# A graph network's tail on one core: bias added during a pass, scale and shift folded into the weights, the self product moved beside the last gathers

## The chip, the cores and the metric
The kernel runs on one core of a Trainium2 chip. A core has TensorE (PE, matrix products, with the weight load PEld beside it), VectorE (DVE), ScalarE (ACT), GpSimd (POOL) and SyncE (SP, used here for transfers), and 16 DMA engines. The metric is the device time of one run in microseconds (us), lower is better.

## What is computed
Four graph layers over 12500 nodes of 128 features and 212500 edges sorted by destination (each node has an edge to itself). The kernel is one program; the change is in the end of the third layer and in the fourth:

```python
def bn(h, g, be):                                   # over the nodes
    return (h - h.mean(0)) * rsqrt(h.var(0) + EPS) * g + be
# third layer, its end
h = relu(bn(conv(h, W2, b2), g2, be2))
x = x + (h @ Wf + bf)
# fourth layer
h  = maximum(layernorm(x), 0)
hn = layernorm(h) * gamma + beta                    # over the 128 features
h_neigh = segment_sum(hn[src], dst) / maximum(deg, 1)
x = x + (hn @ W_self + h_neigh @ W_neigh + b)
```

## The kernel before
All values are float32. The nodes are 98 tiles of 128 rows (NT), handled in 14 groups of 7 (NG, GRP; a group is GW = 896 columns). `xs` holds x, `hs` the normed rows, `F` the sums over neighbours; `xs` and `hs` have the node on the partition, `F` has the feature on the partition, so that a tile of F can be the stationary side of a product as it stands. `W[0]` to `W[3]` and `bias_b[0]` are 128 by 128 tiles for weights and rows spread over the partitions; `bcol` holds single columns. The program is a row of blocks; within one the engines run their own lists, tied by semaphores, and all meet at its end.

**The pass** (`aggregate`, line 752) runs three times in the third and fourth layer. The edges are 1664 pieces of 128. POOL gathers the 128 source rows of a piece from the table `tab` in DRAM into one of 16 buffers (L771); a half is 8 pieces, and POOL starts a half when the one two before it has been used up. PE clears a PSUM bank (L786) and adds the four products of a quad of pieces with their one-hot matrices (L794), 416 quads in all, in six banks. VectorE makes the one-hots of a half (L734) and adds a quad's 512 columns to F (L818). Banks 0 to 5 turn, bank 6 is free, bank 7 holds the column numbers. ScalarE does nothing, and SP loads what the next stage needs (`loading`, L760).

**The Wf stage** (L2018 to L2051): ScalarE makes the normed, rectified group from F into `hT` (L2023), PE makes for each tile a product of a row of ones with the bias row (L2034, contraction over one row) and on top of it the product with Wf (L2035) into one of two buffers `psB`, VectorE adds the group to `xs` (L2044) and makes the row statistics of the group before (L506).

**The norm stages**: `layer_norm` with `next_stats` does the first norm: six short VectorE operations over 98 columns and a root on ScalarE (`mean_and_rstd`, L517 to L527), then ScalarE norms and rectifies tile by tile (L535) while VectorE takes the statistics of the results (L562). The next block does the same for the second norm (L535 again), VectorE multiplies by gamma and adds beta (L2075, L2077), and SP stores each group to `tab` (L2086). POOL clears F at the start of that block (L2059).

**The last stage** (L2096 on), after the last pass, in loops of 7 turns of two groups: ScalarE copies the group of `hs` (L2123) and of F (L2125) into `wk`, PE transposes the first (L2105), ScalarE copies that back (L2127), PE multiplies by W_self (L2111) and the copy of F by W_neigh (L2113), VectorE multiplies by 1/degree (L2138) and adds three times (L2139, L2142, L2144), SP stores the group (L2150).

## Time and profile before

| | |
|---|---|
| time, three runs | 16407.03, 16416.16, 16435.8 us; median 16416.16 |
| the profiled execution's own time | 16408.69 us |
| its span | 16406.9 us, 144880 instructions |
| busy | PE 7513.4 us (46%), weight load 5911.8 (36%), DVE 6627.4 (40%), ACT 1609.5 (10%), POOL 11502.5 (70%) |
| mean granted clock of PE | 0.61 of full speed |
| DMA | 994.05 MB, 61 GB/s over the span |

The profile is that of one execution, and all times in the rows are counted from its span's start. A line such as L771 is that of the kernel's text. The clock has two levels, 0.50 (1.2 GHz) and 1.00 (2.4 GHz); a value between is a mean over a stretch. One fp32 product of 128 by 128 appears as two records, a transpose as one. The profile's own list of the costliest lines has the gathers (L771) on top of the three passes. Busy shares say little here, since the stages have different bounds; the stretches of time below separate them.

### The profile page before, as it was taken

How to read it: one execution, taken by the hardware profiler on the slowest of the kernel's cores; microseconds unless marked ns; L12 is line 12 of the kernel's file. 1: busy time of each engine (PE TensorE's matmuls, PEld its weight loads, DVE VectorE, ACT ScalarE, POOL GpSimd, SP SyncE). 2: the span in 40 equal slices, each digit the busy share in tenths (PEclk: the TensorE clock that was granted, in tenths of full speed). 3: DMA queues.
4: the chain of work that ended last, by engine and by line, in shares of the span. 5: the costliest groups of instructions: out<-in, count | busy, mean ns of one | idle time of the engine just before them, and what ended most of it. 6: DMA issues, size and time to landing. Idle time of an engine off the chain costs nothing. (4 is left out here: it accounts for less than half of the span.)

```text
span 16406.9 us, 144880 instructions
## 1 busy us (share of the span) xinstructions
PE 7513.4 (46%) x37416; PEld 5911.8 (36%) x37416; DVE 6627.4 (40%) x14348; ACT 1609.5 (10%) x4051; POOL 11502.5 (70%) x12116
## 2 busy tenths in 40 slices
PE   1233332333334322137777755555555555555555
PEld 1232232232222111027777743333333333333334
DVE  5555553555555433335555442222322222322223
ACT  3000000000001100013333310000000000200000
POOL 4677774777775777777777727777677777277775
PEclk6566665666665555569999975555555555555555
DMA  5322224222221121124444432222222222122222
GB/s 144 77 63 63 64 62 56 54 54 54 54 54 36 23 37 34 14 52 105 105 105 105 101 73 53 53 53 53 59 53 53 53 53 53 32 53 53 53 53 56
DMA packets 1321172, 994.05 MB, mean 61 GB/s; under 512 B 749050, under 2 KB 1145430, under 8 KB 1318748
## 3 DMA queue, kind: packets, MB, share of 16 engines
q0 software_dynamic: 387456, 692.11, 17.9%
q1 hardware_dynamic: 716340, 277.55, 7.2%
q10 hardware_dynamic: 216904, 18.85, 1.0%
q8 instruction: 205, 3.36, 0.1%
q14 instruction: 267, 2.19, 0.0%
HBM read 868.63 MB, written 132.38 MB: 61 GB/s over the span
## 5 line engine op out<-in xcount | busy, mean ns | idle before, releaser
L771 POOL DMA_INDIRECT wk<-tab,srcT x4992 | 4709.8, 943 | 1876.2 <-issue 1520.1
L794 PE MATMUL PS<-wk 128*128 128x128 f32 x9984 | 2589.9, 441 | 2988.4 <-DMA wk<-tab,srcT 2988.4
L942 POOL DMA_INDIRECT hs<-tab_g,srcT x3328 | 3143.7, 945 | 1053.9 <-issue 1005.0
L794 PEld LDWEIGHTS PS<-wk 128*128 128x128 f32 x9984 | 2222.1, 327 | 3620.4 <-DMA wk<-tab,srcT 3619.6
L818 DVE TENSOR_TENSOR F<-F,PS 128x512 f32 x1248 | 859.2, 688 | 4684.9 <-PE PS L794 4684.9
L1757 POOL DMA_INDIRECT wk<-tab,hs x1776 | 1690.6, 952 | 577.6 <-issue 538.9
L1684 POOL DMA_INDIRECT rec_d<-hs x1664 | 1611.5, 968 | 540.9 <-issue 506.3
L990 PE MATMUL PS<-wk,hs 128*128 128x128 f32 x6656 | 1265.4, 368 | 686.8 <-DVE hs L1019 658.2
L990 PEld LDWEIGHTS PS<-wk,hs 128*128 128x128 f32 x6656 | 1179.0, 274 | 775.2 <-issue 722.7
L1034 DVE TENSOR_TENSOR F<-F,PS 128x126 f32 x3328 | 950.5, 286 | 662.1 <-ACT hs L931 191.4
L1671 PE MATMUL PS<-hs 128*128 128x448 bf16 x416 | 228.2, 548 | 1460.0 <-DVE hs L1566 1460.0
L786 PE MATMUL PS<-wk 1*128 1x512 bf16 x1248 | 751.4, 602 | 112.1 <-DVE wk L734 112.1
L734 DVE TENSOR_TENSOR wk<-PS,locT 128x1024 f32<-128x1024 f32 x624 | 759.2, 1217 | 0.1
L974 PE MATMUL PS<-ident,wk 128*128 128x128 f32 (+1 forms) x104 | 45.2, 434 | 1535.3 <-ACT wk L921 1535.3
L1671 PEld LDWEIGHTS PS<-hs 128*128 128x128 bf16 x416 | 43.2, 104 | 1711.9 <-DVE hs L1566 1711.9
L1788 DVE TENSOR_TENSOR hs<-PS,wts 128x512 f32<-128x512 f32 x444 | 307.2, 692 | 786.1 <-PE PS L1840 671.2
L1825 PE MATMUL PS<-wk,hs 128*128 128x128 f32 x3552 | 621.0, 277 | 0.0
L1798 DVE TENSOR_TENSOR F<-F,PS 128x112 f32 x1776 | 481.6, 271 | 336.5 <-PE PS L1848 161.5
L974 PEld LDWEIGHTS PS<-ident,wk 128*128 128x128 f32 (+1 forms) x104 | 14.7, 142 | 1562.1 <-ACT wk L921 1562.1
L1833 PE MATMUL PS<-ident,hs 128*128 128x128 f32 x1776 | 292.1, 287 | 602.1 <-DVE hs L1807 602.1
L1825 PEld LDWEIGHTS PS<-wk,hs 128*128 128x128 f32 x3552 | 542.3, 193 | 0.0
L1019 DVE TENSOR_TENSOR hs<-hs,PS 128x1024 f32<-128x1024 f32 x416 | 496.1, 1213 | 66.6 <-PE PS L979 66.6
(372 smaller groups left out, 9902.9 us busy)
## 6 DMA issues: line engine op xcount, KB each, us to landing
hs<-tab_b SPq DMA_DIRECT2D x1776, 56.0 KB
wk<-tab,srcT POOLq DMA_INDIRECT x4992, 2.5
hs<-tab_g,srcT POOLq DMA_INDIRECT x3328
wk<-tab,hs POOLq DMA_INDIRECT x1776
rec_d<-hs POOLq DMA_INDIRECT x1664, 2.1
tab<-wk SPq DMA_DIRECT2D x42, 448.0 KB
rec_d<-F SPq DMA_DIRECT2D x1, 15984.0 KB, 49.2
hs<-rec_d SPq DMA_DIRECT2D x444, 36.0 KB
```

The lines of the kernel that those rows point to most:

```text
L734: return v.tensor_tensor(dst, iota_ps[:, 0:w].unsqueeze(1).broadcast_to([P, HALF, w]), loc.unsqueeze(2).broadcast_to([P, HALF, w]), ALU.is ...
L771: pool.indirect_dma_start(gbuf[k % (2 * HALF)], None, table, bass.IndirectOffsetOnAxis(srcT[:, k:k + 1], 0))\
L786: pe.matmul(bank(g % NBK), zeros[:, 0:P], zeros, start=True, stop=False, skip_group_check=True)
L794: last = pe.matmul(to, gbuf[j], onehot[j], start=False, stop=u == QUAD - 1, skip_group_check=True)
L818: v.tensor_tensor(cols, cols, bank(g % NBK), ALU.add).then_inc(added.sem, 1)
L942: pool.indirect_dma_start(gt[n % 2][:, j, :], None, table, bass.IndirectOffsetOnAxis(srcT[:, n * BT + j:n * BT + j + 1], 0))\
L990: last = pe.matmul(tile_of(in_bank(g), u), gt[s][:, j, 0:D], onehot[j % (2 * HALF)], start=True, stop=True)
L1019: v.tensor_tensor(g4, g4, w4.unsqueeze(3).broadcast_to([P, HALF, heads, D // heads]), ALU.mult)\
L1034: v.tensor_tensor(cols, cols, in_bank(k // QUAD)[:, c + 1:c + P - 1], ALU.add).then_inc(added.sem, 1)
L1684: pool.indirect_dma_start(rec_d, bass.IndirectOffsetOnAxis(slot_i[r][:, j:j + 1], 0), tile_of(rec[r], j, RW), None).then_inc(scattered[r]. ...
L1757: pool.indirect_dma_start(tile_of(b_rows[s], u), None, tab, bass.IndirectOffsetOnAxis(comb[s].bitcast(I32)[:, c:c + 1], 0))\
L1825: last = pe.matmul(z, tile_of(a_win[s], u), tile_of(combT[d], u), start=False, stop=True)
```

## The change
Four things change, all in the tail.
- The bias `bf` is no longer multiplied in by one-row products in the Wf stage. During the second of the three passes a new `dve_beside` puts it into PSUM bank 6 (`bias_ps`) and adds it to `xs`, a group at every 16th quad.
- The second norm no longer applies gamma and beta. `hn @ W` is `z @ (gamma * W) + beta @ W`, with z the normed rows, and the sum over neighbours, divided by the degree, keeps beta as it is; so during the last pass VectorE scales W_self and W_neigh by gamma, and PE makes one bias row, beta @ W_self + beta @ W_neigh + b, which VectorE adds to `xs` group by group. In the second norm ScalarE does 8 groups and VectorE 6 (`on_dve`). POOL clears F in the first norm's block, after ScalarE's first group.
- The product of a node's own rows is made during the last pass, in 25 chunks of up to 4 tiles from quad 72 on, one every 12 quads: PE transposes the chunk of `hs` into bank 6, ScalarE copies it to `wk`, four quads later PE multiplies by W_self, four later VectorE adds to `xs`.
- The last stage has per tile one product of F with W_neigh, and one VectorE operation: the product times 1/degree plus `xs`. It has four PSUM buffers and no loop.

```diff
-        def mean_and_rstd(v, act_done):
+        def mean_and_rstd(v, act_done, stats_here=True):
...
-            v.wait_ge(dve_s.sem, dve_s.after(NT))
+            if stats_here:
+                v.wait_ge(dve_s.sem, dve_s.after(NT))
...
-        def aggregate(table, loading=()):
+        def aggregate(table, loading=(), pe_beside=None, dve_beside=None, act_program=None):
...
+                        if pe_beside is not None:
+                            pe_beside(pe, g)
+                if act_program is not None:
+                    block.scalar(act_program)
...
+                        if dve_beside is not None:
+                            dve_beside(v, g)
...
-        aggregate(tab, loading=columns("2") + [(W[0], t["L2_gnn_Wf"]), (bias_b[0], row(t["L2_gnn_bf"]).broadcast_to([P, D])),
-                                               (W[2], row(t["L3_gnn_gamma"]).broadcast_to([P, D])),
-                                               (W[3], row(t["L3_gnn_beta"]).broadcast_to([P, D]))])
+        extra_ps = bank(6)
+        bias_ps = bank(6, P)
+        def add_bias(v, g):
+            if g == 16:
+                v.wait_ge(loads.sem, loads.after(16 * 5))
+                linker(v)(v.tensor_copy(bias_ps, bias_b[0]))
+            if g >= 32 and g % 16 == 0 and g // 16 - 2 < NG:
+                xg = group(xs[:, (g // 16 - 2) * GW:(g // 16 - 1) * GW])
+                v.tensor_tensor(xg, xg, every(bias_ps), ALU.add)
+        aggregate(tab, loading=columns("2") + [(W[0], t["L2_gnn_Wf"]), (bias_b[0], row(t["L2_gnn_bf"]).broadcast_to([P, D]))],
+                  dve_beside=add_bias)
...
-                pe.wait_ge(dve_b.sem, dve_b.after(1))
                 for q in range(NG):
                     b = q % 2
                     pe.wait_ge(dve_a.sem, dve_a.after(q - 1))
                     pe.wait_ge(brought.sem, brought.after(q + 1))
                     for j in range(GRP):
-                        pe.matmul(tile_of(psB[b], j), ones_row, bias_b[0][0:1, :], start=True, stop=False)
-                        last = pe.matmul(tile_of(psB[b], j), tile_of(hT[b], j), W[0], start=False, stop=True)
+                        last = pe.matmul(tile_of(psB[b], j), tile_of(hT[b], j), W[0], start=True, stop=True)
                     last.then_inc(pe_a.sem, 1)
...
-                v.memset(ones_row, 1.0).then_inc(dve_b.sem, 1)
...
-        layer_norm(xs, hs, have_stats=True, next_stats=True)
         with nc.Block() as block:
             @block.gpsimd
             def _(pool):
+                pool.wait_ge(act_c.sem, act_c.after(1))
...
-                    norm_on_act(act, hs, hs, q, ACT.Identity, act_c)
+                    norm_on_act(act, xs, hs, q, ACT.Relu, act_c)
             @block.vector
             def _(v):
                 mean_and_rstd(v, act_a)
                 for q in range(NG):
+                    v.wait_ge(act_c.sem, act_c.after(q + 1))
+                    for j in range(GRP):
+                        c = q * GRP + j
+                        v.bn_stats(st6[:, c * 6:c * 6 + 6], hs[:, c * D:(c + 1) * D]).then_inc(dve_c.sem, 1)
+        dve_s.passed(NT); dve_b.passed(2); dve_c.passed(NT); act_a.passed(1); act_c.passed(NG)
+        with nc.Block() as block:
+            on_dve = [q for q in range(NG) if q % 5 in (1, 3)]
+            @block.scalar
+            def _(act):
+                act.wait_ge(dve_b.sem, dve_b.after(1))
+                act.activation(rstd[:, :], rstd[:, :], ACT.Sqrt).then_inc(act_a.sem, 1)
+                act.wait_ge(dve_b.sem, dve_b.after(2))
+                for q in range(NG):
+                    if q not in on_dve:
+                        norm_on_act(act, hs, hs, q, ACT.Identity, act_c)
+            @block.vector
+            def _(v):
+                mean_and_rstd(v, act_a, stats_here=False)
+                for n, q in enumerate(on_dve):
                     hg = group(hs[:, q * GW:(q + 1) * GW])
-                    v.wait_ge(act_c.sem, act_c.after(q + 1))
-                    v.tensor_tensor(hg, hg, every(W[2]), ALU.mult).then_inc(dve_a.sem, 1)
-                    v.wait_ge(dve_a.sem, dve_a.after(q + 1))
-                    v.tensor_tensor(hg, hg, every(W[3]), ALU.add).then_inc(dve_c.sem, 1)
+                    m3, r3 = (a[:, q * GRP:(q + 1) * GRP].unsqueeze(2).broadcast_to([P, GRP, D]) for a in (mean, rstd))
+                    v.tensor_tensor(hg, hg, m3, ALU.subtract).then_inc(dve_a.sem, 1)
+                    v.wait_ge(dve_a.sem, dve_a.after(n + 1))
+                    v.tensor_tensor(hg, hg, r3, ALU.mult).then_inc(dve_c.sem, 1)
             @block.sync
             def _(sp):
-                for dst, src in ((W[0], t["L3_gnn_W_self"]), (W[1], t["L3_gnn_W_neigh"]),
-                                 (bias_b[0], row(t["L3_gnn_b"]).broadcast_to([P, D]))):
-                    sp.dma_start(dst, src).then_inc(stores.sem, 16)
                 for q in range(NG):
-                    sp.wait_ge(dve_c.sem, dve_c.after(q + 1))
+                    if q in on_dve:
+                        sp.wait_ge(dve_c.sem, dve_c.after(on_dve.index(q) + 1))
+                    else:
+                        sp.wait_ge(act_c.sem, act_c.after(q + 1 - len([o for o in on_dve if o < q])))
                     sp.dma_start(rows_of(tab, q), group(hs[:, q * GW:(q + 1) * GW])).then_inc(stores.sem, 16)
-                sp.wait_ge(stores.sem, stores.after(16 * (NG + 3)))
-        dve_s.passed(NT); dve_b.passed(2); act_a.passed(1); act_c.passed(NG)
-        dve_a.passed(NG)
-        dve_c.passed(NG)
-        stores.passed(16 * (NG + 3))
-        aggregate(tab)
+        gamma, beta = bcol[:, 0:1], bcol[:, 1:2]
+        some_hT = wk[:, 36 * P:40 * P]
+        beta_w = wk[:, 40 * P:41 * P]
+        ones_w = wk[0:1, 41 * P:42 * P]
+        NCH, CH0, CHS = (NT + QUAD - 1) // QUAD, 72, 12
+        tiles_in = lambda c: range(c * QUAD, min(NT, (c + 1) * QUAD))
+        own_cols = lambda a, c: a[:, c * QUAD * P:min(NT, (c + 1) * QUAD) * P]
+        step_of = lambda g, at: (g - CH0 - at) // CHS if g >= CH0 + at and (g - CH0 - at) % CHS == 0 and (g - CH0 - at) // CHS < NCH else None
+        def own_rows_pe(pe, g):
+            if g == 24:
+                pe.wait_ge(dve_b.sem, dve_b.after(1))
+                pe.matmul(bias_ps, beta_w, W[0], start=True, stop=False)
+                pe.matmul(bias_ps, beta_w, W[1], start=False, stop=False)
+                pe.matmul(bias_ps, ones_w, bias_b[0][0:1, :], start=False, stop=True).then_inc(pe_c.sem, 1)
+            c = step_of(g, 0)
+            if c is not None:
+                pe.wait_ge(dve_a.sem, dve_a.after(NG + c))
+                for u, i in enumerate(tiles_in(c)):
+                    last = pe.transpose(tile_of(extra_ps, u), hs[:, i * P:(i + 1) * P], ident[:, :])
+                last.then_inc(pe_a.sem, 1)
+            c = step_of(g, 4)
+            if c is not None:
+                pe.wait_ge(dve_b.sem, dve_b.after(3))
+                pe.wait_ge(act_a.sem, act_a.after(c + 1))
+                for u, i in enumerate(tiles_in(c)):
+                    last = pe.matmul(tile_of(extra_ps, u), tile_of(some_hT, u), W[0], start=True, stop=True)
+                last.then_inc(pe_b.sem, 1)
+        def own_rows_act(act):
+            for c in range(NCH):
+                act.wait_ge(pe_a.sem, pe_a.after(c + 1))
+                act.wait_ge(pe_b.sem, pe_b.after(c))
+                act.copy(some_hT[:, 0:len(tiles_in(c)) * P], extra_ps[:, 0:len(tiles_in(c)) * P]).then_inc(act_a.sem, 1)
+        def own_rows_dve(v, g):
+            if g == 20:
+                v.wait_ge(loads.sem, loads.after(16 * 5))
+                v.memset(ones_w, 1.0)
+                linker(v)(v.tensor_copy(beta_w, beta.broadcast_to([P, P])))
+                v.nop().then_inc(dve_b.sem, 1)
+            if g == 28:
+                v.wait_ge(pe_c.sem, pe_c.after(1))
+                for w in W[0:2]:
+                    v.tensor_scalar(w, w, gamma, None, ALU.mult).then_inc(dve_b.sem, 1)
+            if g >= 30 and g % 3 == 0 and g // 3 - 10 < NG:
+                q = g // 3 - 10
+                xg = group(xs[:, q * GW:(q + 1) * GW])
+                v.tensor_tensor(xg, xg, every(bias_ps), ALU.add).then_inc(dve_a.sem, 1)
+            c = step_of(g, 8)
+            if c is not None:
+                v.wait_ge(pe_b.sem, pe_b.after(c + 1))
+                xc = own_cols(xs, c)
+                v.wait_ge(dve_a.sem, dve_a.after(NG))
+                v.tensor_tensor(xc, xc, extra_ps[:, 0:len(tiles_in(c)) * P], ALU.add).then_inc(dve_a.sem, 1)
+        aggregate(tab, loading=[(W[0], t["L3_gnn_W_self"]), (W[1], t["L3_gnn_W_neigh"]),
+                                (bias_b[0], row(t["L3_gnn_b"]).broadcast_to([P, D])),
+                                (gamma, colv(t["L3_gnn_gamma"])), (beta, colv(t["L3_gnn_beta"]))],
+                  pe_beside=own_rows_pe, dve_beside=own_rows_dve, act_program=own_rows_act)
+        pe_a.passed(NCH); pe_b.passed(NCH); pe_c.passed(1); act_a.passed(NCH); dve_a.passed(NG + NCH); dve_b.passed(3)
...
+        made = [PS[:, b * 1024:b * 1024 + GW] for b in range(4)]
...
+                for q in range(NG):
+                    pe.wait_ge(dve_a.sem, dve_a.after(q - 3))
+                    for j in range(GRP):
+                        c = q * GRP + j
+                        last = pe.matmul(tile_of(made[q % 4], j), F[:, c * P:(c + 1) * P], W[1], start=True, stop=True)
+                    last.then_inc(pe_a.sem, 1)
...
+                for q in range(NG):
+                    v.wait_ge(pe_a.sem, pe_a.after(q + 1))
+                    for j in range(GRP):
+                        c = q * GRP + j
+                        xj = xs[:, c * P:(c + 1) * P]
+                        last = v.scalar_tensor_tensor(xj, tile_of(made[q % 4], j), rdeg[:, c:c + 1], xj, ALU.mult, ALU.add)
+                    last.then_inc(dve_a.sem, 1)
...
```

**The order, place 1: PE at the Wf stage.** Before, from the start of the stage (waits in brackets):

```order
L2026 UNCONDITIONAL_BRANCH [waits barrier_Pool_Activation_PE_DVE_SP_release]
L2034 MATMUL PS<-wts,wk 128x128 [waits brought,dve_a,dve_b]
L2035 MATMUL PS<-wts,wk 128x128
L2034 MATMUL PS<-wts,wk 128x128
L2035 MATMUL PS<-wts,wk 128x128
```

After:

```order
L2045 UNCONDITIONAL_BRANCH [waits barrier_Pool_Activation_PE_DVE_SP_release]
L2052 MATMUL PS<-wts,wk 128x128 [waits brought,dve_a]
L2052 MATMUL PS<-wts,wk 128x128 x6
L2052 MATMUL PS<-wts,wk 128x128 [waits brought,dve_a]
L2052 MATMUL PS<-wts,wk 128x128 x6
```

The one-row products (L2034) are out from between the others, so that a group is seven equal products behind one wait.

**Place 2: PE in the last pass, at a quad with a chunk.** Before, a quad and the start of the next:

```order
L786 MATMUL PS<-wk 128x512 [waits added]
L794 MATMUL PS<-wk 128x128 [waits onehot_ready,gathered0]
L794 ISA
L794 MATMUL PS<-wk 128x128
L794 ISA
L794 MATMUL PS<-wk 128x128
L794 ISA
L794 MATMUL PS<-wk 128x128
L786 MATMUL PS<-wk 128x512 [waits added]
L794 MATMUL PS<-wk 128x128 [waits gathered1]
```

After, the quad that has the own product's matmuls:

```order
L787 MATMUL PS<-wk 128x512 [waits added]
L795 MATMUL PS<-wk 128x128 [waits onehot_ready,gathered0]
L795 ISA
L795 MATMUL PS<-wk 128x128
L795 ISA
L795 MATMUL PS<-wk 128x128
L795 ISA
L795 MATMUL PS<-wk 128x128
L2157 MATMUL PS<-wts,wk 128x128 [waits act_a,dve_b]
L2157 MATMUL PS<-wts,wk 128x128 x3
L787 MATMUL PS<-wk 128x512 [waits added]
L795 MATMUL PS<-wk 128x128 [waits gathered1]
```

Four products with a wait for ScalarE's copy now stand between a quad's last product and the clearing of the next quad's bank; four quads earlier it is four transposes (L2150) with a wait for VectorE.

**Place 3: VectorE in the last stage.** Before, one group (the loop's register work left in):

```order
L2138 ISA [waits pe_b]
L2138 TENSOR_TENSOR F<-PS,rdeg 128x896
L2139 REGISTER_ALU
L2139 TENSOR_TENSOR xs<-xs,PS 128x896
L2140 REGISTER_ALU
L2141 REGISTER_ALU [waits dve_a]
L2142 TENSOR_TENSOR xs<-xs,F 128x896 [waits dve_c]
L2143 ISA
L2144 TENSOR_TENSOR xs<-xs,wts 128x896 [waits dve_b]
```

After, the last two groups:

```order
L2214 SCALAR_TENSOR_TENSOR xs<-PS,rdeg,xs 128x128 x6
L2214 SCALAR_TENSOR_TENSOR xs<-PS,rdeg,xs 128x128 [waits pe_a]
L2214 SCALAR_TENSOR_TENSOR xs<-PS,rdeg,xs 128x128 x6
L2197 UNCONDITIONAL_BRANCH
```

Four operations of 896 columns became seven of 128, with one wait a group instead of four.

## Rows read from the trace of the kernel before

**Rows 1.** Stretches: us, busy us of each engine, PEclk granted, DMA share, GB/s

```profile
13987.00:14129.00 142.00, 141.07 (x391) 97.35 (x391) 30.47 (x97) 15.45 (x14) 0.00 (x0) 0.50 0.00 0
...
14189.80:14227.80 38.00, 0.00 (x0) 0.00 (x0) 28.41 (x27) 37.95 (x98) 0.00 (x0) 0.50 0.50 145
...
16319.80:16406.90 87.10, 61.53 (x490) 57.92 (x490) 59.76 (x56) 36.31 (x42) 0.00 (x0) 0.93 0.25 74
...
11840.00:11860.00 20.00, 20.00 (x178) 19.70 (x177) 17.35 (x17) 9.74 (x9) 0.00 (x0) 1.00 0.66 199
```

**Rows 2.** The same view, first to last gather of each pass

```profile
9707.20:11784.00 2076.80, 1080.92 (x3727) 777.88 (x3727) 520.82 (x622) 0.00 (x0) 1566.15 (x1660) 0.50 0.21 56
11869.38:13946.10 2076.72, 1083.64 (x3736) 779.74 (x3736) 521.47 (x623) 0.00 (x0) 1569.90 (x1664) 0.50 0.20 53
14234.04:16310.90 2076.86, 1083.52 (x3736) 779.62 (x3736) 521.52 (x623) 0.00 (x0) 1570.00 (x1664) 0.50 0.20 53
```

**Rows 3.** Line L771, all gathers: duration ns min/median/max; idle before, times

```profile
L771 POOL DMA_INDIRECT wk<-tab,srcT x4992: 940/944/961, 9707.2 to 16309.9; - x200
...
  PE PS L794: 5.1, 1
```

**Rows 4.** Timeline (start us, us, engine, line) within the second pass

```profile
13923.90 0.94 POOL L771 DMA_INDIRECT wk<-tab,srcT  x1 [0.30 <-issue]
...
13924.95 0.69 DVE L818 TENSOR_TENSOR F<-F,PS 128x512 f32 x1 [3.17 <-PE PS L794]
...
13927.71 2.07 PE L794 MATMUL PS<-wk 128*128 128x128 f32 x8 [2.36 <-DMA wk<-tab,srcT]
```

**Rows 5.** Groups by line, then timeline, Wf stage

```profile
L2023 ACT ACTIVATE wk<-F,bcol 128x896 f32<-128x896 f32 x14 | 15.8, 1135 | 109.7 <-PE PS L2035 108.2 <-PEq L1967 1.4
...
13987.93 0.76 PE L2034 MATMUL PS<-wts,wk 1*128 1x128 f32 x2 [37.19 <-ACT wk L2023]
...
14129.85 1.09 DVE L2044 TENSOR_TENSOR xs<-xs,PS 128x896 f32<-128x896 f32 x1 [7.68 <-PE PS L2035]
14130.86 2.80 DVE L506 BATCH_NORM_STATS2 st<-xs 128x6 f32<-128x128 f32 x14
```

**Rows 6.** Timeline, projection after the first pass

```profile
11830.49 4.88 PE L627 MATMUL PS<-wts,wk 128*128 128x128 f32 x28 [37.09 <-ACT wk L662]
11833.84 1.09 DVE L679 TENSOR_TENSOR wk<-PS,dinv 128x896 f32<-128x896 f32 x1 [4.82 <-PE PS L627]
...
11835.97 1.73 PE L627 MATMUL PS<-wts,wk 128*128 128x128 f32 x14
```

**Rows 7.** Line L521; then timeline, norm stages

```profile
L521 DVE TENSOR_SCALAR rstd<-rstd x4: 211/214/9860, 235.6 to 14178.1; 128x98 f32<-128x98 f32 x4
...
14142.73 1.45 DVE L562 BATCH_NORM_STATS2 st<-hs 128x6 f32<-128x128 f32 x7 [1.25 <-ACT hs L535]
...
14176.89 10.98 POOL L2059 MEMSET F<- 128x13056 f32 x1 [230.84 <-POOLq L544]
...
14189.80 37.95 ACT L535 ACTIVATE hs<-hs,nmr,rstd 128x128 f32<-128x128 f32 x98 [1.19 <-DVEq L528]
...
14233.51 0.27 DVE L805 MEMSET wk<- 1x256 uint32 x1 [3.51 <-PEq L2056]
```

**Rows 8.** Timeline, last stage

```profile
16320.94 1.75 PE L2105 MATMUL PS<-ident,wk 128*128 128x128 f32 x7 [5.43 <-ACT wk L2123]
...
16323.85 3.06 PEld L2111 LDWEIGHTS PS<-wts,wk 128*128 128x128 f32 x14 [1.56 <-issue]
...
16402.28 1.09 DVE L2144 TENSOR_TENSOR xs<-xs,wts 128x896 f32 x1
```

**Rows 9.** Timeline in an earlier layer; then ScalarE copies by line and form

```profile
5114.01 1.90 DVE L1589 SCALAR_TENSOR_TENSOR xs<-PS,sm,xs 128x128 f32<-128x128 f32 x7
5115.94 1.45 DVE L506 BATCH_NORM_STATS2 st<-xs 128x6 f32<-128x128 f32 x7
...
L1860 ACT COPY wk<-PS 128x512 f32<-128x512 f32 x444 | 260.4, 586 | 1312.5 <-PE PS L1833 1312.5
```

56 lines of the change are left out of this document (9 added, 47 removed).

## The prediction

> **What bounds the kernel now.** I read the stages of the tail first (a table of busy times by stretch), then the gathers, then the order of work in time inside each stage that the edit touches. The tail has three kinds of stage. A *pass* is 1664 indirect gathers, and the three passes take 2076.80, 2076.72 and 2076.86 us from first to last gather [rows 2], although the first carries a 6.4 MB load beside it and the second seven small ones. POOL issues a gather each 1.25 us: 0.94 us busy and 0.30 us of issue [rows 4]; in 4992 gathers it waited for PE once, 5.1 us [rows 3]. So a pass is as long as its gathers are. Between the passes other engines set the pace. The Wf stage is bound by PE: 141.07 us busy in 142 at a granted clock of 0.50, the 1.2 GHz level [rows 1]. The norm stages are bound by ScalarE, and the last stage by a ring PE, ScalarE, PE, with PE 61.53 us and VectorE 59.76 us busy in 87.1 [rows 1]. Of the 16406.9 us span only these stretches can shrink: the edit's gain lies in about 280 us of it.
>
> **Wf stage: 98 one-row matmuls go.** Now each tile has a bias matmul with one contraction row ahead of the real one. First matmul at 13987.93, last add to xs at 14129.85, then 2.80 us of row statistics, done 14133.66 [rows 5]. Without the bias matmuls three engines feed each other per group of 7 tiles. ScalarE needs 1.14 us [rows 5]. VectorE needs 1.01 us for the add (from its start to the first statistics) plus half of 2.80, 2.41 us, say 2.45 with its wait [rows 5]. PE needs 7 matmuls: the same shape right after a pass, in the projection, took 4.88 us for two groups with the first result ready for VectorE 3.35 us after the start; later groups take 1.73 us there [rows 6]. So PE is slow for one group and then faster than VectorE, which becomes the bound: first add at 13987.93 + 3.35 = 13991.28; 1.10 us for it, since no statistics stand behind it; 12 further steps of 2.45 us to the last add, 14021.8; then 3.8 us as now (14129.85 to 14133.66): 14025.6. **Saved 108.1 us.** If PE stayed at 1.2 GHz it would need 3.06 us a group (14 records of weight loads in the last stage's first group [rows 8]), more than VectorE's 2.45: 14 x 3.06 = 42.8, end 14034.8, 9.2 us less saved. The trace shows both behaviours: the projection's PE came to speed within two groups and then worked at 1.73 us a group, while this stage stayed at 0.50 through 141 us of busy PE [rows 1, 6]. I take the fast one, since the projection has exactly the matmuls that will be left, and the one-row ones are what sets this stage apart.
>
> The Trainium skill, page "TensorE: Matmul & The Clock Gate", Part 1, says that sustained activity releases the throttle; by that rule this stage should have been at full clock today. The trace disagrees here (0.50 through the stage), so I don't rest the forecast on it; by the rule the sum stays as above, and by the row of this stage alone it would be the 9.2 us less.
>
> The bias is added instead in the pass before, 14 VectorE adds with the bias row in PSUM, one per 16 quads; an add of this shape is 1.09 us [rows 5]. In a pass VectorE is idle more than 3 us before every quad's add (3.17 us before this one of 0.69 [rows 4]; a quad is 5 us), so these cost nothing; bare they would be 15.3 us.
>
> **The norm stages.** The first is ScalarE's 98 activations, unchanged. Between the two a rstd operation of 98 columns took 9.86 us where it takes 0.21 elsewhere, exactly while POOL cleared F (10.98 us from 14176.89) [rows 7]. The clear moves into the first norm, behind ScalarE's first group, and nobody waits for F until the pass. **Saved 9.65 us.** Beside the clear there now run row statistics; if these were held up for all 10.98 us, they have 1.25 us of idle time in each group of 2.70 us [rows 7] and catch up in 9 of the 13 groups left, so at worst 1 to 2 us.
>
> The Trainium skill, page "SBUF — State Buffer", section "Who interferes with whom", has the shared port of GpSimd and VectorE as an exclusive lock which a one-input operation outside the two-port modes doesn't need. The 9.86 us row agrees with the lock; that statistics don't need it is shown by no row here, and it would make those 1 to 2 us zero.
>
> In the second norm ScalarE keeps 8 groups of 14; a group is 37.95/14 = 2.71 us [rows 7], so 21.7 us instead of 37.95. VectorE takes six groups at 2 x 1.09 plus waits, 13.3 us beside it, and drops gamma and beta. Now ScalarE ends at 14227.75, two VectorE operations and the store follow, and the pass's first VectorE instruction is at 14233.51 [rows 7], 5.8 us behind. After, two stores are issued together behind ScalarE's last group. A store is 448 KB; the stage moves 145 GB/s at a DMA share of 0.50, so 290 at full, 1.6 us a store [rows 1]; all 14 are 22.1 us, just under the time they have, 2.7 + 22.1 + about 2. So the tail is 3.5 (one store and the change of stage) + 1.6 + 0.4 issue + some queueing, again 5.8. **Saved 16.3 us**, 1.5 either way.
>
> **The pass: the self product beside the gathers.** At quad 72 and each 12 after, 25 times, PE gets four transposes and, four quads on, four matmuls. Cold transposes are 1.75 us for 7, so 1.0 for four; four matmuls are 8 records, at the pass's clock 2.08 us [rows 4, 8]. PE is idle for 2.36 us in each quad before the next gathered rows land [rows 4]. Either fits. If it did not, there is a second cover: the last gather of the quad that PE finished at 13929.78 was issued at 13923.90 [rows 4], its buffers are needed 9 gathers x 1.248 = 11.2 us after that, so the ring of 16 buffers has 5.3 us to spare. PE's waits there are for ScalarE's copy (0.59 us for this shape [rows 9], and four quads, 20 us, to do it) and for VectorE's add, four quads back. VectorE's 14 + 25 adds lie in idle time like the ones above. The five loads stand at the head of the pass, as others do in the first two. **Cost 0.** With all cover gone: PE 25 x 3.1 = 77 us, VectorE 14 x 1.09 + 25 x 0.69 = 32.5 us.
>
> **The last stage.** Now 16319.8 to 16406.9, 87.1 us, some 5.3 us a group in the steady part. After, a group is 7 PE matmuls straight from F and 7 VectorE operations (product times 1/degree plus xs) of 128 columns, three inputs, one in PSUM. Just this form stands in L1589: 7 in 1.90 us, the next operation 1.93 us after the first [rows 9]. PE at full clock does a group in 1.73 us [rows 6], below 1.90, and has four output buffers; stores need 1.6. VectorE bounds: the pass ends so that the stage starts at 16319.8 as now [rows 1]; first group cold, + 3.35 [rows 6] + 0.1 = 16323.3; 14 x 1.90 = 26.6; then 3.5 us as now from the last add (16403.37) to the end of the span [rows 8]: 16353.4. **Saved 53.5 us.** With PE cold throughout, 14 x 3.06 + 0.3 + 1.9 + 3.5 = 48.5, 15.0 us less.
>
> **Sum.** 108.1 + 9.65 + 16.3 + 53.5 = 187.5 us off the profiled execution's 16408.69, 16221. The median of the three runs shown is 7.5 us above that execution, so 16228.
>
> **Rivals.**
> *PE stays at 1.2 GHz in one or both stages.* For it: the 141 us at 0.50, and that VectorE now paces PE (1.7 us busy of 2.45). Against it: the projection, PE 1.73 of about 2.4 us a group plus transposes, and the last stage at 0.93 [rows 1, 6]. 9 to 24 us less saved: 16237 to 16252.
> *The side work shows in the pass.* The gathers' rhythm is broken by PE's or VectorE's extra work. Against it: three equal passes with unequal company. Price up to 77 us, 16305; half is likelier, 16265.
> *Stores bound the ends.* The highest rate at which the trace shows such stores over a stretch is 199 GB/s, in the projection, at a share of 0.66 [rows 1]. If that were all, a store would be 2.3 us: 14 of them 32.3 us against 26.6 in the last stage, and 2.7 + 32.3 + 2 = 37 against 27.5 in the norm, 15 us less saved: 16243. Against it: the share leaves a third of the engines' time free.
> *Slower than before.* PE executes in order, and 50 new blocks now wait in its queue for ScalarE and VectorE ahead of the next quad. Each costs nothing until it holds PE for more than 5.3 us beyond its idle time; to eat 187 us, each must hold it 187/50 = 3.7 us more, 9 us in all, twice a chunk. That would give 16420 and more. The copy waited for is 0.59 us and was asked for 20 us before; very unlikely.
> *The change doesn't do what it says:* the emitted order has the one-row matmuls gone and 56 activations for 98, so this has no chance worth naming.
>
> **How the numbers follow.** Forecast 0.74; cold PE 0.12; stores 0.06; side work 0.06; slower 0.02. The range takes in, on the low side, the run spread (lowest of before 9 us under its median), 1.5 us of the norm's tail, and about 4 us for VectorE's groups overlapping as the 14 statistics do (2.80 for two sevens of 1.45 [rows 5, 7], 0.1 us at each of 27 seams and waits): 16213. Above, cold PE in both stages and some of the stores' price: 16262. About 0.2% (33 us) is what a measurement of this kernel can tell from no change; all cases but the last are beyond it. Faster 0.97, same 0.01, slower 0.02.
>
> **What would show it.** The Wf stage about 38 us from first matmul to last statistics, clock 1.00 after the first two groups; no long rstd operation; second norm with ScalarE busy 21.7 us; the last pass still 2077 us from first to last gather, with PE busier by about 77 us; the last stage 34 us, VectorE without gaps. The forecast is wrong if the last pass is longer than 2080 us, if either stage shows 0.50 throughout, or if VectorE's gaps in the last stage wait for PE.

## The result and the profile after

| | before | after |
|---|---|---|
| time, median (lowest to highest) | 16412.28 us (16407.03 to 16435.8) | 16220.34 us (16217.2 to 16221.78), 4 runs |
| ratio | | 0.9882, 95% interval 0.9867 to 0.9896 |
| span of the profiled execution | 16406.9 us | 16218.8 us |
| mean granted clock of PE | 0.61 | 0.616 |

The page of the changed kernel begins so (busy us, share of the span, instructions):

```profile
span 16218.8 us, 144257 instructions
PE 7472.1 (46%) x37226; PEld 5868.0 (36%) x37226; DVE 6606.0 (41%) x14431; ACT 1567.2 (10%) x3992; POOL 11504.3 (71%) x12116
```

The busy times moved by 44 us at most, the span by 188.1 us. So the place of the work moved, not its amount, and only a view by stretches can show where. Of the changed kernel, in the columns of [rows 1] (stretch, its length, busy us of PE, weight load, VectorE, ScalarE and POOL, granted clock, DMA share, GB/s): the first, second and later part of the Wf stage, the two norms, the pass, the last stage.

```profile
13987.00:13991.00 4.00, 3.81 (x18) 3.84 (x19) 0.44 (x1) 1.51 (x3) 0.00 (x0) 0.50 0.01 4
13991.00:13995.00 4.00, 4.00 (x28) 4.00 (x28) 2.07 (x5) 1.83 (x2) 0.00 (x0) 0.71 0.00 0
13995.00:14020.00 25.00, 19.85 (x155) 17.77 (x153) 25.00 (x87) 11.34 (x10) 0.00 (x0) 1.00 0.00 1
14029.00:14067.00 38.00, 0.00 (x0) 0.00 (x0) 18.96 (x92) 37.80 (x98) 10.98 (x1) 0.50 0.00 0
14072.00:14099.50 27.50, 0.00 (x0) 0.00 (x0) 12.72 (x13) 21.55 (x56) 0.00 (x0) 0.50 0.82 234
14105.10:16185.00 2079.90, 1125.90 (x4043) 827.52 (x4043) 549.47 (x665) 14.41 (x25) 1565.97 (x1660) 0.51 0.19 53
16185.00:16218.80 33.80, 24.97 (x196) 24.81 (x196) 25.50 (x98) 0.00 (x0) 0.00 (x0) 0.85 0.66 191
```

Where [rows 1] had PE busy for 141.07 of 142 us at 0.50, it is now at 0.50 for 4 us, at 0.71 on average for the next 4, and at 1.00 in the 25 us after them; and VectorE is the one without a gap (25.00 of 25). ScalarE's second norm has 56 activations instead of 98. The last stage is 33.3 us instead of 87.

The timeline of the changed kernel at the start of the Wf stage (start, us, engine, line, operation, count, idle time before it and who ended it):

```profile
13987.19 9.39 PE L2052 MATMUL PS<-wts,wk 128*128 128x128 f32 x56 [37.20 <-ACT wk L2042]
13990.56 1.09 DVE L2060 TENSOR_TENSOR xs<-xs,PS 128x896 f32<-128x896 f32 x1 [4.93 <-PE PS L2052]
13993.57 1.09 DVE L2060 TENSOR_TENSOR xs<-xs,PS 128x896 f32<-128x896 f32 x1 [1.93 <-PE PS L2052]
...
14021.76 1.07 DVE L2060 TENSOR_TENSOR xs<-xs,PS 128x896 f32<-128x896 f32 x1
```

VectorE waits for PE twice, at the first two groups, and then adds a group every 2.35 us (13993.57 to 14021.76 in 12 steps). In [rows 5] it waited 7.68 us for PE before the last add.

The same view in the norm stages:

```profile
14031.91 1.45 DVE L2091 BATCH_NORM_STATS2 st<-hs 128x6 f32<-128x128 f32 x7 [2.93 <-ACT hs L536]
14031.94 10.98 POOL L2074 MEMSET F<- 128x13056 f32 x1 [86.62 <-ACT hs L536]
...
14069.83 0.21 DVE L522 TENSOR_SCALAR rstd<-rstd 128x98 f32<-128x98 f32 x1
...
14071.90 21.65 ACT L536 ACTIVATE hs<-hs,nmr,rstd 128x128 f32<-128x128 f32 x56 [1.19 <-DVEq L529]
...
14074.73 20.01 SPq L2122 DMA_DIRECT2D tab<-hs  x14
...
14099.40 0.27 DVE L811 MEMSET wk<- 1x256 uint32 x1 [14.58 <-PEq L2093]
```

The clear of F is as long as in [rows 7], 10.98 us, but now statistics run beside it, at their usual 1.45 us for seven, and the operation that took 9.86 us takes 0.21. ScalarE ends at 14093.55, yet the pass's first VectorE instruction is at 14099.40: 5.85 us.

And in the last stage, in place of [rows 8]:

```profile
16185.48 24.97 PE L2204 MATMUL PS<-wts,F 128*128 128x128 f32 x196 [4.15 <-PEq L757]
16188.84 1.90 DVE L2214 SCALAR_TENSOR_TENSOR xs<-PS,rdeg,xs 128x128 f32<-128x128 f32 x7 [6.70 <-PE PS L2204]
16190.77 23.15 SPq L2221 DMA_DIRECT2D out_dram<-xs  x13
16191.73 23.60 DVE L2214 SCALAR_TENSOR_TENSOR xs<-PS,rdeg,xs 128x128 f32<-128x128 f32 x91 [0.98 <-PE PS L2204]
```

Thirteen groups in one run of 23.60 us without a gap: VectorE sets the pace, and PE ends 5 us before it (16210.45 and 16215.33).

**By stage.** The table gives for each kernel the us between the same points of the timelines: Wf from PE's first product to the first operation of the following `mean_and_rstd`; norm 1 from there to that of the second one; rstd 2 from there to ScalarE's first activation of the second norm; norm 2 to the pass's first copy on VectorE; the pass to the first operation of the last stage (before: ScalarE's first copy; after: PE's first product; f3: PE's first transpose); and the last stage to the end of the span. "Tail" is their sum. Executions differ by up to 29 us in where the Wf stage begins (13983.8 to 14013.0): five of those below (e1, f2, e5, e6, f1) have gathers of 947 ns in the median instead of 944 and passes 4 us longer, whatever their edit, so the experiments are read by stage. Ahead of the Wf stage the edit touches only the second pass, with the 14 bias adds in it and two small loads fewer. From the first to the start of the last gather that pass takes 2075.73 us before, 2075.87 after, and 2075.85 in e2, which has no such adds: they cost nothing, as forecast. All gathers of the kernel after, as in [rows 3]; those of e6_own_x8 are 941/947/963:

```profile
L772 POOL DMA_INDIRECT wk<-tab,srcT x4992: 938/944/961, 9706.0 to 16175.7; - x200
```

| kernel | Wf | norm 1 | rstd 2 | norm 2 | pass | last | tail | run, us |
|---|---|---|---|---|---|---|---|---|
| before | 146.05 | 42.95 | 12.87 | 43.91 | 2086.16 | 87.03 | 2418.97 | 16412.28 |
| after | 38.67 | 42.82 | 3.22 | 27.70 | 2085.88 | 33.32 | 2231.61 | 16220.34 |
| e1_one_row | **146.04** | 42.97 | 3.22 | 27.69 | 2089.98 | 32.24 | 2342.14 | 16350.36 |
| e2_full_row | **49.75** | 42.97 | 3.21 | 27.69 | 2085.90 | 33.17 | 2242.69 | 16229.98 |
| f2_half_one_row | **96.73** | 42.82 | 3.21 | 27.69 | 2090.08 | 32.85 | 2293.38 | 16302.32 |
| e3_clear_late | 37.84 | 42.82 | **12.86** | 27.73 | 2085.90 | 33.15 | 2240.30 | 16227.55 |
| e4_norm_on_act | 37.41 | 42.82 | 3.21 | **41.49** | 2086.04 | 32.58 | 2243.55 | 16234.12 |
| e8_split_norms | 37.74 | **32.15** | 3.21 | **27.72** | 2085.99 | 33.00 | 2219.81 | 16208.16 |
| e5_own_x4 | 38.63 | 42.82 | 3.21 | 27.70 | **2089.97** | 33.06 | 2235.39 | 16250.18 |
| e6_own_x8 | 38.51 | 42.82 | 3.22 | 27.71 | **2090.00** | 32.95 | 2235.21 | 16246.72 |
| f1_own_x16 | 38.40 | 42.83 | 3.22 | 27.70 | **2207.58** | 32.31 | 2352.04 | 16364.77 |
| e7_wide | 37.18 | 42.82 | 3.22 | 27.70 | 2085.98 | **36.72** | 2233.62 | 16220.31 |
| f3_self_late | 37.42 | 42.82 | 3.22 | 27.71 | **2085.93** | **63.39** | 2260.49 | 16246.16 |
| f4_best | 37.22 | **32.14** | 3.22 | 27.69 | 2085.85 | **32.14** | 2218.26 | 16207.12 |

Bold is what an edit touches. The unedited stages give the spread: Wf 37.2 to 38.7, last 32.2 to 33.3, the norms 0.15 at most, the pass 2085.9 to 2086.0 or, with the slower gathers, 2090.0 to 2090.1. f3 takes work out of the pass, and the pass is no shorter for it. The stages are those of one execution each; in the last column before, after, e8 and f4 have medians of four runs, the others one execution.

### The profile page after: what moved, and what is told of

The parts are those of the page before. It is cut to its first block and busy times, and to the rows that moved or that the text cites. A ratio compares the mean times of both kernels' runs of the same rounds, so it can differ in the third digit from the quotient of the medians.

```text
span 16218.8 us, 144257 instructions
## 1 busy us (share of the span) xinstructions
PE 7472.1 (46%) x37226; PEld 5868.0 (36%) x37226; DVE 6606.0 (41%) x14431; ACT 1567.2 (10%) x3992; POOL 11504.3 (71%) x12116
## 5 line engine op out<-in xcount | busy, mean ns | idle before, releaser
L1832 PE MATMUL PS<-ident,wk 128*128 128x128 f32 x1776 | 499.3, 281 | 123.1 <-DMA wk<-tab,hs 93.3
```

The lines of the kernel that those rows point to most:

```text
L1832: pe.matmul(z, tile_of(b_rows[s], u), ident[:, :], is_transpose=True, start=True, stop=False)
```

## Experiments: what held PE at half clock

Each edit is to the kernel after. The question is whether the Wf stage lost its 107 us to the number of products or to their kind. "..." stands for lines left out.

**e1_one_row** takes the bias back into the Wf stage as one-row products, and out of the pass.

```diff
...
-                        last = pe.matmul(tile_of(psB[b], j), tile_of(hT[b], j), W[0], start=True, stop=True)
+                        pe.matmul(tile_of(psB[b], j), ones_row, bias_b[0][0:1, :], start=True, stop=False)
+                        last = pe.matmul(tile_of(psB[b], j), tile_of(hT[b], j), W[0], start=False, stop=True)
...
```

> The changed kernel with the Wf bias back as 98 products over one row, and no bias add in the pass; all else as changed. Theory (the one-row products hold PE at 1.2 GHz and cost the whole gain of the stage): stage 145.7 us long again at granted clock 0.50, run time 16220 + 107 = 16327. Rival (the clock hung on something else in the old kernel, such as what ran before): clock rises as it did without them, 196 records more at full speed, stage about 14 x 3.6 + 5 = 55 us, 16237.

The stretch of its Wf stage, columns as above:

```profile
14006.00:14147.00 141.00, 140.64 (x389) 97.15 (x390) 30.46 (x97) 14.85 (x14) 0.00 (x0) 0.50 0.00 1
```

The stage takes 146.04 us, with the clock at 0.50: the row of [rows 1] again. So the rest of the change has nothing to do with this stage's time. The run was expected at 16327 and took 16350: it is one of the executions with the slower gathers.

**e2_full_row** has just as many products and no bias adds in the pass either, but the bias product contracts over 128 rows: a tile filled with 1/128 times the bias row spread over all partitions.

```diff
...
-                        last = pe.matmul(tile_of(psB[b], j), tile_of(hT[b], j), W[0], start=True, stop=True)
+                        pe.matmul(tile_of(psB[b], j), W[2], bias_b[0], start=True, stop=False)
+                        last = pe.matmul(tile_of(psB[b], j), tile_of(hT[b], j), W[0], start=False, stop=True)
...
```

> As the run with the one-row products, but the bias product has 128 rows: a tile of 1/128 against the bias row on all partitions. As many products, the same result. Theory (the one-row shape, not the number of products, keeps PE at 1.2 GHz): the clock reaches 1.00 within two groups, 28 records a group in about 3.4 us, stage 14 x 3.4 + 8 = 56 us, 16238. Rival (twice the products in alternation is what holds it, or the clock stays low in any case): 0.50 throughout, 2 x 3.06 us a group, stage 90 us, 16272.

```profile
13986.00:13990.00 4.00, 4.00 (x27) 4.00 (x25) 0.00 (x0) 0.39 (x1) 0.00 (x0) 0.66 0.01 4
13990.00:13994.00 4.00, 4.00 (x38) 4.00 (x37) 1.46 (x2) 1.58 (x2) 0.00 (x0) 1.00 0.00 0
13994.00:14030.00 36.00, 36.00 (x325) 36.00 (x324) 28.55 (x95) 12.04 (x11) 0.00 (x0) 1.00 0.01 1
```

The same count of products, PE's records without a gap as in e1, and the clock is 1.00 from 4 us on. The stage takes 49.75 us, 11 more than after and 96 less than e1. So of the 107.4 us that the edit saved here only 11 were the doubled number of products (PE needs 3.12 us a group then, more than VectorE's 2.35). The other 96 were their kind; the next run shows that this is not the clock alone.

**f2_half_one_row** asks whether one-row products can also bring a fast PE down: full rows in groups 0 to 6, one row in 7 to 13.

```diff
...
+                        if q < NG // 2:
+                            pe.matmul(tile_of(psB[b], j), W[2], bias_b[0], start=True, stop=False)
+                        else:
+                            pe.matmul(tile_of(psB[b], j), ones_row, bias_b[0][0:1, :], start=True, stop=False)
...
```

> The Wf stage with a bias product for every tile: of 128 rows in groups 0 to 6, of one row in groups 7 to 13. It separates a clock that one-row products fail to raise from one that they bring down. Theory (the alternation with one-row products brings it down): 1.00 in the first half, 3.2 us a group; 0.50 soon after group 7 begins, 10.1 us a group; stage 24 + 71 = 97 us. Rival (once up it stays up as long as PE is busy): 1.00 to the end, stage about 60 us or less.

```profile
14022.00:14030.00 8.00, 8.00 (x74) 8.00 (x73) 5.98 (x18) 3.29 (x3) 0.00 (x0) 1.00 0.00 0
14030.00:14060.00 30.00, 30.00 (x107) 21.39 (x105) 9.98 (x34) 4.65 (x5) 0.00 (x0) 0.62 0.00 1
14060.00:14085.00 25.00, 25.00 (x70) 17.24 (x70) 6.21 (x23) 2.27 (x2) 0.00 (x0) 0.50 0.00 1
```

PE's products in the timeline show two things apart. L2056 is the product with Wf, L2053 the bias product over 128 rows, L2055 the one over one row:

```profile
14009.39 0.63 PE L2056 MATMUL PS<-wts,wk 128*128 128x128 f32 x2
14009.82 0.63 PE L2053 MATMUL PS<-wts 128*128 128x128 f32 x2
...
14031.46 0.39 PE L2053 MATMUL PS<-wts 128*128 128x128 f32 x2
14031.68 0.39 PE L2056 MATMUL PS<-wts,wk 128*128 128x128 f32 x2
14032.00 0.48 PE L2055 MATMUL PS<-wts,wk 1*128 1x128 f32 x2
14032.41 0.49 PE L2056 MATMUL PS<-wts,wk 128*128 128x128 f32 x2
...
14036.57 0.49 PE L2056 MATMUL PS<-wts,wk 128*128 128x128 f32 x2
14036.99 0.79 PE L2055 MATMUL PS<-wts,wk 1*128 1x128 f32 x2
14037.71 0.80 PE L2056 MATMUL PS<-wts,wk 128*128 128x128 f32 x2
```

First, the alternation is slow at either clock. At 1.00 the products start 0.223 us apart with full rows (14 of them in 3.12 us) and 0.416 us apart as soon as every second one has a single row (12 in 4.99 us, from 14032.00 to 14036.99), while the clock is still 1.00. At 0.50 it is 0.43 us (14009.39 to 14009.82) against 0.72 (14036.99 to 14037.71). Second, by 14036.99 the clock has fallen from 1.00 to 0.50. A group of 14 products takes 3.12 us at 1.00 with full rows, 5.8 with the alternation at 1.00, and 10.13 with it at 0.50. By these rows the 96 us between e1 and e2 are an estimated 38 for the slower pace of the alternation (14 x 2.7) and 60 for the clock (14 x 4.3); e2's own start at 0.50 takes the rest back.

PE's matmul records had no gap when its clock fell (30.00 of 30, 25.00 of 25), so that it was busy by the profile did not keep it fast. The weight loads did have gaps (17.24 of 25 us, against 8.00 of 8 with full rows). Whether the single row itself or the slower pace behind it brings the clock down was not separated. In the kernel after, PE's records have gaps too (19.85 of 25 us), and the clock is 1.00 all the same. The Trainium skill, page "TensorE: Matmul & The Clock Gate", Part 1, says that sustained activity releases the throttle; for products over 128 rows the runs agree (after and e2), for a stream in which every second one has a single row they don't, if activity is what the profile counts as busy (e1, f2, before), and the measurement decides.

## Experiments: the norm stages

**e3_clear_late** puts the clear of F back where it was, at the start of the second norm's block.

```diff
-                pool.wait_ge(act_c.sem, act_c.after(1))
-                pool.memset(F[:, :], 0.0)
...
+            @block.gpsimd
+            def _(pool):
+                pool.memset(F[:, :], 0.0)
```

> The changed kernel with the clearing of F back at the head of the second norm. Theory (the clear holds up the one rstd operation that stands beside it): that operation is 9.86 us again, run time 16220 + 9.65 = 16230. Rival (that operation is slow for its own reasons, or the old place of the clear mattered only with the old loads beside it): 0.21 us, 16220.

Its line L522 (durations in ns: min, median, max):

```profile
L522 DVE TENSOR_SCALAR rstd<-rstd x4: 211/214/9854, 235.0 to 14067.2; 128x98 f32<-128x98 f32 x4
```

The 9.65 us are back in full, in rstd 2 and nowhere else. That the clear held up no statistics in the kernel after is in its timeline above: 1.45 us for seven, as without it.

**e4_norm_on_act** gives ScalarE all 14 groups of the second norm.

```diff
-            on_dve = [q for q in range(NG) if q % 5 in (1, 3)]
+            on_dve = []
```

> The changed kernel with all 14 groups of the second norm on ScalarE. Theory (ScalarE sets the length of this block, stores follow close): ScalarE 37.9 us instead of 21.65, tail shorter by one store queued behind, 16220 + 15 = 16235. Rival (the 14 stores are the bound, 22 to 32 us): 5 to 10 us only, 16227.

The stage takes 41.49 us, 13.8 more than after, although ScalarE worked 16.1 us longer (37.78 for 21.65). The missing 2.3 us are in the tail: here the next stage begins 3.7 us behind ScalarE's end, in the kernel after 6.05. Something else was late there.

**e8_split_norms** goes the other way, VectorE taking 7 of the 14 groups of the second norm, and 4 of the first, where it now also subtracts the mean and does the maximum and the product with rstd in one operation.

```diff
...
+        first_dve = (1, 5, 8, 11)
...
+                        v.scalar_tensor_tensor(hg, hg, 0.0, r3, ALU.max, ALU.mult).then_inc(dve_a.sem, 1)
...
-            on_dve = [q for q in range(NG) if q % 5 in (1, 3)]
+            on_dve = [q for q in range(NG) if q % 2]
```

> The changed kernel with VectorE taking 4 of the 14 groups of the first norm as well, and 7 instead of 6 in the second. Theory (ScalarE bounds both norm blocks): first norm 10 x 2.70 = 27.0 us of ScalarE, VectorE 4 x 2.2 + 14 x 1.37 = 28 us, so 28 to 29 us instead of 37.8, 9 us less; second 18.9 of ScalarE instead of 21.65, but 14 stores need 22.1 at full rate, so 1 us less; 16210 in all. Rival (VectorE gets in its own way, since it waits for ScalarE's groups in order): no gain in the first norm, 16219.

In the second norm ScalarE was done 2.7 us earlier (18.95 us), and the stage took 27.72 for 27.70: nothing. The stretches of that stage, first of the kernel after:

```profile
14071.90:14076.00 4.10, 0.00 (x0) 0.00 (x0) 3.97 (x4) 4.10 (x11) 0.00 (x0) 0.50 0.08 23
14076.00:14080.00 4.00, 0.00 (x0) 0.00 (x0) 3.93 (x5) 4.00 (x12) 0.00 (x0) 0.50 1.01 283
...
14092.00:14096.00 4.00, 0.00 (x0) 0.00 (x0) 0.00 (x0) 1.55 (x5) 0.00 (x0) 0.50 0.99 280
```

and then of e8:

```profile
14063.00:14067.00 4.00, 0.00 (x0) 0.00 (x0) 3.93 (x5) 4.00 (x11) 0.00 (x0) 0.50 1.01 285
...
14079.00:14083.00 4.00, 0.00 (x0) 0.00 (x0) 0.00 (x0) 0.00 (x0) 0.00 (x0) 0.50 1.01 284
```

The DMA engines are full from the first store to the last, also in four microseconds in which no engine computes. 14 stores of 448 KB at 283 GB/s are 22.7 us; with 2.8 us to the first one, 2.2 of the 27.7 are left behind the last. The stores bound this stage, and a division of the norm between engines that leaves the first store where it is can't shorten it. In the first norm, which stores nothing, the same edit gave 10.7 us (9 were expected), which is the 4 groups of 2.70 us that ScalarE no longer does. Time of e8: 16208.16 us (16204.25 to 16210.59, 4 runs), ratio to before 0.9879 (0.9862 to 0.9895).

## Experiments: the cover in the pass

The forecast put the own product's price at nothing, with PE's idle time (2.36 us a quad) and the spare 5.3 us of the gather ring as cover. Three kernels repeat each chunk's product, with the same result, to find the cover's size.

**e5_own_x4** makes it four times.

```diff
-                for u, i in enumerate(tiles_in(c)):
-                    last = pe.matmul(tile_of(extra_ps, u), tile_of(some_hT, u), W[0], start=True, stop=True)
+                for _ in range(4):
+                    for u, i in enumerate(tiles_in(c)):
+                        last = pe.matmul(tile_of(extra_ps, u), tile_of(some_hT, u), W[0], start=True, stop=True)
```

> The changed kernel with each chunk's own product in the last pass made four times over (the same result is written again): blocks of 16 products in place of 4, 7.1 us of PE work at 1.2 GHz. Theory (two covers: 2.36 us of PE idle time per quad, and behind it 5.3 us of the ring of 16 gather buffers): the quad after is late by 4.8 us and nobody sees it, 16220. Rival (only the idle time covers): 25 x 4.8 = 119 us more, 16339.

**e6_own_x8** makes it eight times:

```diff
+                for _ in range(8):
```

> The same with each chunk's own product made eight times over, 14.3 us of PE work at 1.2 GHz. Theory (covers of 2.36 + 5.3 us): 6.6 us too long each time, 25 x 6.6 = 165 us more, 16385, POOL waiting for PE 25 times; if PE comes to full clock within the block, the block is nearer 10 us and the cost 25 x 2 to 4 = 50 to 100 us. Rival (only the idle time covers): 25 x 11.9 = 298 us, 16518. If nothing in the pass binds but POOL: 16220.

**f1_own_x16** makes it sixteen times:

```diff
+                for _ in range(16):
```

> Each chunk's own product in the last pass made sixteen times over. In the run with eight, the block of 64 records took 8.85 us since PE reached full clock inside it, the quad after was 5 us late, and POOL waited 7 times, 6.0 us in all. Theory (cover of 2.36 + 5.3 = 7.7 us, and one quad's product at full clock to come): 128 records take about 17.3 us, so the quads of the next half are done some 8 to 9 us too late for POOL, 25 times: the pass 200 to 225 us longer, 2290 to 2310 us instead of 2085.9. Rival (what PE is late it makes up, so that POOL loses only part): 50 to 100 us.

The passes are 2089.97 (e5), 2090.00 (e6) and 2207.58 us (f1). Those of e1 and f2, with gathers of 947 ns too and a single product, are 2089.98 and 2090.08. So 4 and 8 times cost nothing, and 16 times cost 117.6 us, 4.9 us for each of the 24 full chunks (the last chunk has two tiles). The theory of two covers of 7.7 us in all missed twice: it gave 50 to 165 us for e6 and 200 to 225 for f1. PE in e6 and then in f1, at one of the blocks:

```profile
14508.70 2.08 PE L795 MATMUL PS<-wk 128*128 128x128 f32 x8 [2.34 <-DMA wk<-tab,srcT]
14510.57 8.85 PE L2158 MATMUL PS<-wts,wk 128*128 128x128 f32 x64
...
14519.67 1.16 PE L795 MATMUL PS<-wk 128*128 128x128 f32 x8
```

```profile
14511.75 15.93 PE L2158 MATMUL PS<-wts,wk 128*128 128x128 f32 x128
```

POOL's waits for PE in the pass of f1 (us in total, times, longest):

```profile
POOL wk L772 <- PE PS L795: 124.4, 24, 6.0
```

A block of 8.85 us costs nothing, though it is near the edge: six of POOL's gathers in that pass start on PE's release, none later than its usual 0.3 us of issue. One of 15.93 us makes POOL wait for PE once a full chunk. 15.93 less the 4.9 lost gives a cover of some 11 us (an estimate), where the forecast's rows gave 2.36 + 5.3 = 7.7. The rows of e6 show where more may come from: inside the block the clock rises (0.50 to 14513, 1.00 from 14515), and the late quads are then done in 1.16 us instead of 2.08 and follow each other without waiting, so PE catches up while the ring still holds. That this makes up the whole difference of 3 us was not measured apart. In the kernel after, POOL waited for PE once in 4992 gathers, 5.5 us, as before [rows 3].

## Experiments: the last stage

**e7_wide** does the VectorE work in two operations of 896 columns a group instead of seven fused ones of 128.

```diff
...
-                        last = v.scalar_tensor_tensor(xj, tile_of(made[q % 4], j), rdeg[:, c:c + 1], xj, ALU.mult, ALU.add)
...
+                    v.tensor_tensor(group(fg), group(made[q % 4]), r3, ALU.mult).then_inc(dve_c.sem, 1)
...
+                    v.tensor_tensor(xg, xg, fg, ALU.add).then_inc(dve_a.sem, 1)
```

> The changed kernel with the last stage's seven three-input operations of 128 columns replaced by two of 896 (product times 1/degree, then plus xs). Theory (VectorE sets the pace and is the only thing that moves): 2 x 1.01 to 1.09 and a wait for the first result instead of 1.89 us a group, 2.2 us, 14 x 0.3 = 4 us more, 16224. Rival (PE at 1.65 us a group or the stores at 1.6 are the real bound): within 1 us of 16220.

The stage takes 36.72 us, 3.4 more than after (4 were expected). A group is 2.13 us of VectorE instead of 23.60/13 = 1.815. The run's time (16220.31) doesn't show it; the stages before happened to be shorter. One execution's total can't carry a difference of 3 us, the stage can.

**f3_self_late** takes the own product out of the pass and back into the last stage: transposes, ScalarE's copy, product with W_self, one more add, with two output buffers for four.

```diff
...
+                    for j in range(GRP):
+                        last = pe.transpose(tile_of(turned_ps, j), hs[:, q * GW + j * P:q * GW + (j + 1) * P], ident[:, :])
...
+                        last = pe.matmul(tile_of(own_ps, j), tile_of(hT[q % 2], j), W[0], start=True, stop=True)
...
+                    v.tensor_tensor(xg, xg, own_ps, ALU.add).then_inc(dve_c.sem, 1)
```

> The changed kernel with the product of the node's own rows back in the last stage (transposes, ScalarE's copy, products with W_self, one VectorE add of 896 columns a group), all else as changed: one product of F straight from F, the seven three-input operations, bias in the pass. Theory (of the 53.7 us of the last stage, moving the own rows out was the larger part, since with them PE and ScalarE form a ring again): PE 0.93 + 1.73 + 1.73 = 4.4 us a group, VectorE 1.02 + 1.9 = 2.9; stage 14 x 4.4 + 9 = 71 us instead of 33.3. Rival (the gain came from VectorE's four wide operations becoming seven small ones and from the copies dropped): 14 x 3.0 + 7 = 49 us.

PE in its steady part:

```profile
16202.57 0.93 PE L2204 MATMUL PS<-ident,hs 128*128 128x128 f32 x7
16203.34 1.73 PE L2209 MATMUL PS<-wts,F 128*128 128x128 f32 x14
16204.90 1.73 PE L2214 MATMUL PS<-wts,wk 128*128 128x128 f32 x14
16206.46 0.93 PE L2204 MATMUL PS<-ident,hs 128*128 128x128 f32 x7
```

The stage takes 63.39 us, 30.1 more than after and 23.6 less than before. Both forecasts missed: 71 had added up PE's records, 0.93 + 1.73 + 1.73 = 4.4 us a group, and 49 was VectorE's work alone. The rows show PE without a gap: 0.77, 1.56 and 1.56 us from start to start, 3.89 us a group. So over half of this stage's 53.7 us came from taking the own rows out of it, and it was worth it since it took PE out of the bound's place. The other 23.6 us came from the rest (F straight as an operand, one VectorE pass over a group for several, bias out). Of that part no run took more apart than e7, whose two wide operations for seven fused ones are 3.4 us.

**f4_best** takes e8's split of the first norm (the second norm stays as in the kernel after) and one more: 4 of the 14 groups of the last stage are multiplied by 1/degree on ScalarE, VectorE only adds.

```diff
...
+            on_act = [q for q in range(NG) if q % 3 == 2]
...
+                        last = act.activation(wk[:, n * GW + j * P:n * GW + (j + 1) * P], tile_of(made[q % 4], j), ACT.Identity,
+                                              scale=rdeg[:, c:c + 1])
...
+                        v.tensor_tensor(xg, xg, wk[:, n * GW:(n + 1) * GW], ALU.add).then_inc(dve_a.sem, 1)
```

> The changed kernel with the first norm split as in the earlier run (4 of 14 groups on VectorE), the second as changed, and in the last stage 4 of 14 groups scaled by ScalarE (7 activations of 128 columns) so that VectorE only adds them, 1.02 instead of 1.89 us. Theory (the last stage is bound by VectorE, and the stores at a DMA share of 0.88 come next): first norm 32.2 us again; last stage loses 4 x 0.87 = 3.5 us of VectorE but 14 stores at 1.55 us leave 2 to 3: 30.5 to 31.5 us. Run time 16220 - 10.7 - 2.5 = 16207. Rival (ScalarE's group of 2.7 us comes late in a stage that consumes one in 1.9): last stage 33 us or more, 16210.

16207.12 us (16207.06 to 16208.95, 4 runs), ratio to before 0.9879 (0.9862 to 0.9895): 13.2 us under the kernel after, whose four runs all lie above; 10.7 of it is the first norm. The last stage took 32.14 us, where 30.5 to 31.5 were expected, just 0.1 under the lowest of the unedited ones (32.2 to 33.3), and the median is 1 us from e8's: that split has shown no gain of its own. One of its stretches says why there is little to get:

```profile
16192.00:16197.00 5.00, 5.00 (x47) 5.00 (x46) 5.00 (x16) 1.91 (x7) 0.00 (x0) 1.00 1.01 288
```

The DMA share, 0.87 to 0.89 in the kernel after, is now at 1.01. VectorE was done 28.0 us after PE's first product instead of 29.9, but the span ended 4.1 us behind it instead of 3.5. That fits the stores as the next bound here; no run tested it.

## Why the prediction was right

The sum was 16221 us against the profiled execution, which is a span of 16219.2 (the execution lies 1.8 us over its span); measured 16218.8. So close a hit is in part luck: inside the two largest terms errors of 1 to 2 us cancel each other, and 0.7 us came from where the Wf stage began (13987.19 instead of 13987.93). The 7.5 us added for the median did not come: the median of before moved to 16412.28 with more runs, and the time after lies 7.7 us under the forecast of 16228, inside its range. That step, taking a median of three runs with one high one, was the least sound of the forecast and the largest part of its miss.

| term | forecast | measured | |
|---|---|---|---|
| Wf stage | 108.1 | 107.4 | two errors, below |
| rstd | 9.65 | 9.65 | e3: all of it is the clear |
| second norm | 16.3 | 16.2 | right size, wrong bound |
| pass | 0 | 0.3 less | cover larger than counted |
| last stage | 53.5 | 53.7 | two errors, below |
| first norm | 0 | 0.1 less | |

**Wf stage.** The choice between the two clocks was right, and e1, e2 and f2 show its reason as the forecast had it: the one-row products. What the forecast didn't see is that they also slow the alternating products at an unchanged clock, by an estimated 38 us of the 107 (f2). Its sum didn't need that, since it took the stage before as measured. Of its working, the first add came 3.37 us after the first product (3.35 forecast). The forecast let VectorE take over after one cold group, that is, one at 0.50; the second was cold too, and the second add came 3.01 us behind the first instead of 1.10, 1.9 us lost. How long this lasts differs between executions of the same stage (1.64 us in e7, at a clock of 0.63 in the first 4 us), and most of the spread of 37.2 to 38.7 is that. The 12 steps were 2.35 us instead of 2.45, 1.2 us won: the seam between add and statistics was counted too long. Together 0.7 us.

**Second norm.** The size was right, the step behind it was not. The forecast had ScalarE as the bound and the stores "just under the time they have". e8 shows the reverse: ScalarE 2.7 us shorter, stage unchanged. That the size came out is luck in part: ScalarE's own chain would be 21.65 us and the 3.7 that e4 shows behind ScalarE, 25.4 in all, and the forecast put 5.8 behind it, "some queueing" among that, and so reached 27.5. The store price worked out from [rows 1], 1.58 us at a full share, was nearly right (22.7/14 = 1.62), and the rejection of the rival that took the highest rate seen, 199 GB/s, for a ceiling was right: 283 to 288 GB/s were reached. What should have been concluded from 22.1 us of stores behind a first group of 2.8 and ahead of some 2 us is that they are the longer chain.

**The clear.** The worst case of 1 to 2 us for statistics beside the clear was 0: the first norm is 42.82 us with the clear beside it (after) and without it (e3). The Trainium skill, page "SBUF — State Buffer", section "Who interferes with whom", has the lock taken by tensor_scalar in its two-port modes and not by an instruction with one SBUF input outside them; the trace agrees, 9.85 us for the one (e3) and 1.45 us for seven of the other, as ever.

**The pass.** From first to last gather it is 2076.7 us, below the 2080 at which the forecast would have been wrong. PE's own work there, by line and operation in the changed kernel's pass (count, busy us, mean ns, idle before):

```profile
L795 PE MATMUL PS<-wk 128*128 128x128 f32 x3328 | 846.8, 434 | 953.6 <-DMA wk<-tab,srcT 953.6
...
L2157 PE MATMUL PS<-wts,wk 128*128 128x128 f32 x196 | 46.2, 416 | 0.0
L2150 PE MATMUL PS<-ident,hs 128*128 128x128 f32 x98 | 26.1, 421 | 0.0
```

46.2 + 26.1 = 72.3 us of new work (77 forecast), but PE is busy only 42 us longer than in [rows 2]: the records of neighbouring groups overlap, and after some of the chunks the clock rises for a while (1.16 us for a quad's products, at 14530.50 for one), which takes some 16 us off the gathers' products and 6 off the clears of PSUM. The step that failed by its size is the cover, 7.7 us for 11. It erred to the safe side, since it was worked out at the clock of the pass. The rival of slower than before put its point at blocks that hold PE for 9 us beyond its idle time, 11.4 us in all, twice a chunk. With a cover of some 11 us such blocks would cost 0.4 us each and not 3.7, so even that point was too near (an estimate from f1).

**Last stage.** First add 3.36 us after the first product (3.45 forecast). Again the second group was cold: 0.98 us that the forecast didn't have. The 13 further groups were 1.815 us each instead of 1.90, 1.1 us less: 1.90 is the length of a record of seven, and the next seven start before it ends. The forecast had read that very seam in [rows 9] as 1.93. PE was not the bound, as forecast; back to back its seven products are 1.56 us (f3), where 1.73 was assumed.

The 4 us that the low end kept for such overlaps came to 2.3 us in the two stages, and two cold second groups took 2.9 back.

## What to carry to other kernels

Don't add a bias with products of one row between full ones where TensorE is the bound: here they nearly doubled the time of each product at an unchanged clock (0.223 to 0.416 us), and then halved the clock of all of them. Spread the row over all partitions and contract over 128 (11 us here for 98 of them, not 107), or add it where another engine idles. Before dividing a stage's work among engines, work out its stores at a full DMA share as a chain of its own, from the first group to the last landing; where this is the longest chain, the division gives nothing (e8's second norm), where nothing is stored it gives all (its first). And where single executions of a program differ by more than an edit is worth, compare the stages that the edit touches between fixed points of the timeline.

## What was not expected of the hardware

- When every second product had one contraction row, products at a clock of 1.00 started 0.416 us apart instead of 0.223 (f2), and at 0.50 0.72 us apart instead of 0.43.
- A PE that is busy 100% of the time by its matmul records fell from 1.00 to 0.50 of its clock in such a stream (f2), and stayed there for 141 us (e1, before), while with 128 rows in all it was at 1.00 in 4 to 8 us (e2, after).
- In the pass, where the clock is at 0.50, a block of 32 products (64 records) brought it up, and the gathers' products behind it ran at nearly twice the pace (e6: 1.16 us for 2.08).
- 14 stores of 448 KB reached 283 GB/s at a DMA share of 1.00 (f4: 288), 1.6 us each.
- On VectorE seven fused operations of 128 columns, one input in PSUM, are faster than two of 896 columns with the same result: 1.815 us against 2.13.
